# A three-part transformer kernel: first part reordered, and idle stretches of the matrix engine filled with transposes of the identity

### What does this kernel compute?

```python
x  = L0_attn_x
xn = _layernorm(x)                       # mean and variance over the 128 channels
# 1. patch attention: 16 heads of 8 channels, in groups of 20 tokens taken with stride 2
x_pad = concat([xn, zeros]); qkv = x_pad[:, PATCH_INDEX] @ Wqkv.T
attn  = softmax(q @ k.T * 8**-0.5); x_pad[PATCH_INDEX] = attn @ v
y1 = x_pad[:, :2048] @ Wout.T + bout
# 2. two layers of windowed attention (8 heads of 64, window 64, looks one window back) and a gated FFN
for l in range(2):
    h = shift_token(t)                   # upper 64 channels come from the token before
    q, k, v = split(h @ wqkv[l])
    q = l2norm(q) * q_scale[l]; k = l2norm(k) * k_scale[l]     # t / clip(norm(t), 1e-12)
    q, k = rotary_xpos(q, k)             # tables of cos and sin, with a scale by position
    t = t + local_attention(q, k, v) @ wo[l]
    h = layernorm(shift_token(t)) * ln_g[l] + ln_b[l]
    a, g = split(h @ w1[l] + b1[l]); t = t + (a * gelu(g)) @ w2[l] + b2[l]
out = x + y1 + t
```

### What was edited?

Ten edits, all in the order of the lists or in small additions:

1. VectorE normalises spans 2 and 3 before the patch steps, and no longer in steps 0 and 1.
2. GpSimd waits for all 16 normalised tiles before it scales the first table.
3. GpSimd's list is reordered: the split of wqkv goes between the tables; `split_first(2)` and `(3)` move from the loop of layer 0 (behind tiles 1 and 3) to the first part; the split of w1's second layer moves between `sum_rotated(0)` and `scale_rotated(0)`.
4. ScalarE rounds wqkv in patch steps 0 and 1 (before: 2 and 3) and the shifted input in steps 2 to 5 (before: 3 to 6).
5. ScalarE makes the inverse deviations of spans 2 and 3 before it copies span 1 (before: after it).
6. ScalarE squares tile 0 after the copy of the last patch probabilities (before: ahead of it), and tile 1 in the loop after `take_k(0)` (before: ahead of the loop). VectorE sums the squares of tile 1 in the loop too.
7. The floor on the sum of squares is a `tensor_reduce` with maximum over pairs (the sum, a constant) instead of a `tensor_scalar`, in all 32 tiles. The constant is written once by a GpSimd memset.
8. TensorE gets 16 transposes of the identity ahead of the first input transpose.
9. TensorE gets 12 of them between the turned patch outputs and the projection of tile 1.
10. TensorE gets 8 of them ahead of, and 8 behind, the turning of q and k of tile 0.

```diff
-        ss = sb("ss", [P, 2 * HEADS])
+        ss_pair = sb("ss_pair", [P, 2 * HEADS, 2])
+        ss = ss_pair[:, :, 0]
...
+        idle_ps = bank(3)
...
+            pool.memset(ss_pair[:, :, 1], NORM_FLOOR_SQ).then_inc(zeroed, 1)
...
-            pool.wait_ge(scale_in, 32)
-            for table, table_in in ((cos_w, cos_in), (sin_w, sin_in)):
+            def scale_table(table, table_in):
...
-            split_wqkv(0)
-            split_first(0)
-            pool.wait_ge(masks_in, 16)
-            pool.tensor_copy(masks[:], masks_f).then_inc(masks_done, 1)
-            split_first(1)
-            pool.wait_ge(w1_in, 16)
-            for other in range(LAYERS):
+            def split_w1(other):
...
+            pool.wait_ge(scale_in, 32)
+            pool.wait_ge(xn_done, TILES)
+            scale_table(cos_w, cos_in)
+            split_wqkv(0)
+            scale_table(sin_w, sin_in)
+            split_first(0)
+            split_first(1)
+            pool.wait_ge(masks_in, 16)
+            pool.tensor_copy(masks[:], masks_f).then_inc(masks_done, 1)
+            split_first(2)
+            split_first(3)
+            pool.wait_ge(w1_in, 16)
+            split_w1(0)
...
                         sum_rotated(n + 1)
+                        if n == -1:
+                            split_w1(1)
+                            pool.wait_ge(w1_split, 2 * LAYERS)
                         scale_rotated(n + 1)
...
-                    if layer == 0 and t in (1, 3):
-                        split_first(2 + t // 2)
-                        pool.wait_ge(h_split, 3 + t // 2)
...
+            def keep_busy(count):
+                for _ in range(count):
+                    pe.transpose(idle_ps[:, 0:P], ident, ident)
...
                     pe.wait_ge(const_in, 16)
+                    keep_busy(16)
                     turn_input(0)
...
             turn_patch_out(0)
+            keep_busy(12)
             project_qk(0, 1)
...
                         project_v(n + 1)
+                        if n == -1:
+                            keep_busy(8)
                         turn(n + 1, 0, t == -1)
                         turn(n + 1, 1, t == -1)
+                        if n == -1:
+                            keep_busy(8)
...
                 if t in (2, 3):
                     take_input(t)
-                    if t == 2:
+                if t in (0, 1):
+                    if t == 0:
                         act.wait_ge(wqkv_in[0], 16)
-                    round_part(0, (t - 2) * W_PART)
-                if 3 <= t < 3 + SPANS:
-                    round_first(t - 3)
+                    round_part(0, t * W_PART)
+                if t in (2, 3, 4, 5):
+                    round_first(t - 2)
...
-                    take_input(1)
                     input_rstd(2)
                     input_rstd(3)
-                if t == A_STEPS:
-                    norms(0)
+                    take_input(1)
 
             over_patches(act, patch_step, in_front)
+            norms(0)
             inverse_norms(0)
-            norms(1)
...
-                    if there(t + 2) and not is_at(t, -1):
+                    if there(t + 2) and (layer == 0 or t >= 0):
                         norms(n + 2)
...
-                if t in (0, 1):
-                    normalize_input(t + 2)
...
-                dve.tensor_scalar(ssc[:], ss[:], NORM_FLOOR_SQ, None, ALU.max).then_inc(ss_done, 1)
+                dve.tensor_reduce(ssc[:], ss_pair[:], AX.X, ALU.max).then_inc(ss_done, 1)
...
                     input_stats(3)
+                    normalize_input(2)
+                    normalize_input(3)
```

More of the change, by code:

```diff
@@ L445, in shift_input @@
                              xin[64:P, g * WIDE:(g + 1) * WIDE]).then_inc(xs_in[g], 16)
-            sp.wait_ge(zeroed, 8)
+            sp.wait_ge(zeroed, 9)
             shift_input(0)
@@ L953, in _ @@
             act.preload_act_table_set("natural_log_exp_and_others")
-            act.wait_ge(zeroed, 8)
+            act.wait_ge(zeroed, 9)
             def input_rstd(g):
@@ L1259, in in_front @@
                     input_stats(3)
+                    normalize_input(2)
+                    normalize_input(3)
                     dve.wait_ge(const_in, 16)
                     dve.wait_ge(a_ones_done, 2)
+                    dve.wait_ge(zeroed, 9)
             over_patches(dve, patch_step, in_front)
@@ L1272, in _ @@
             put_patches(1)
-            sum_squares(1)
             for layer in range(LAYERS):
```

5 lines of the change are left out of this document (2 added, 3 removed).

### What did one profiled run look like?

One profiled execution on the slowest core, in us unless ns is written; L12 is line 12 of the kernel. 1 busy time (PEld: TensorE's weight loads), 2 busy tenths in 40 slices (PEclk: granted clock), 3 DMA queues, 4 the chain that ended last, 5 costly groups with the idle time before them and its releaser, 6 DMA issues. The chain is left out here.

```text
span 404.8 us, 10584 instructions
## 1 busy us (share of the span) xinstructions
PE 353.8 (87%) x3911; PEld 270.3 (67%) x3943; DVE 280.8 (69%) x478; ACT 288.7 (71%) x878; POOL 255.3 (63%) x236
## 2 busy tenths in 40 slices
PE   1748578999999999987799677999999999988995
PEld 1636456887888888755456355888888888755562
DVE  3876657788877877647768556877877877465363
ACT  2625238988999999974374687898998898874630
POOL 2656766998998888833025569888888888520000
PEclk9968869999999999998999989999999999999999
DMA  6953231223223222210500012322222222200001
GB/s 212 352 110 104 80 117 40 48 61 72 54 60 75 55 59 67 62 33 8 215 0 2 0 39 53 73 54 62 61 65 62 68 59 60 62 15 6 26 26 53
DMA packets 35298, 27.63 MB, mean 68 GB/s; under 512 B 19077, under 2 KB 29231, under 8 KB 34735
## 3 DMA queue, kind: packets, MB, share of 16 engines
q1 hardware_dynamic: 34959, 26.49, 24.9%
q10 hardware_dynamic: 288, 0.46, 0.4%
HBM read 9.64 MB, written 1.05 MB: 26 GB/s over the span
## 5 line engine op out<-in xcount | busy, mean ns | idle before, releaser
L1073 ACT ACTIVATE probs<-ps,neg_max 128x128 f32<-128x128 f32 x256 | 89.8, 377 | 6.9 <-DVE neg_max L1278 5.9
L598 POOL TENSOR_TENSOR qkn<-work 128x512 f32<-128x512 f32 x64 | 80.5, 1280 | 10.3 <-PE ps L790 3.8
L606 POOL TENSOR_TENSOR qkn<-qkn,rnorm 128x512 f32<-128x512 f32 x64 | 65.4, 1043 | 25.7 <-ACT rnorm L1027 25.7
L612 POOL TENSOR_TENSOR probs_n<-probs,row_inv 128x512 f32<-128x512 f32 x64 | 66.5, 1040 | 20.3 <-DVE row_inv L1283 17.7
L1073 ACT ACTIVATION_READ_ACCUMULATOR probs<-ps,neg_max 128x1 f32 x256 | 55.4, 216 | 0.0
L1020 ACT ACTIVATE work<-ps 128x1024 f32<-128x1024 f32 x32 | 32.8, 1025 | 25.7 <-DVE work L1234 15.3
L1278 DVE TENSOR_REDUCE neg_max<-ps 128x4 f32<-128x512 f32 x64 | 41.0, 681 | 9.9 <-PE ps L806 9.9
L187 PE MATMUL ps<-wqkv_hi,h_hi 128*128 128x512 f32 x96 | 43.1, 449 | 0.0
L1234 DVE TENSOR_TENSOR work<-ps,cos_w 128x1024 f32<-128x1024 f32 x32 | 39.0, 1220 | 2.9 <-PE ps L189 2.3
L1224 DVE TENSOR_REDUCE ss<-work 128x16 f32<-128x1024 f32 x32 | 38.8, 1212 | 3.1 <-ACT work L1020 2.8
L820 PE MATMUL ps<-small,probs_n 128*128 128x128 f32 x256 | 35.8, 280 | 4.8 <-POOL probs_n L612 2.7
(11 more groups left out here) (127 smaller groups left out, 736.2 us busy)
## 6 DMA issues: line engine op xcount, KB each, us to landing
v_off<-v_tok SPq DMA_DIRECT2D x64, 128.0 KB, 2.3
k_t<-k_t SPq DMA_DIRECT2D x30, 128.0 KB, 2.2
cos_w<-in_cos_t SPq DMA_DIRECT2D x2, 1024.0 KB, 7.4
sin_w<-in_sin_t SPq DMA_DIRECT2D x2, 1024.0 KB, 9.4
x_shift<-x SPq DMA_DIRECT2D x64, 32.0 KB, 1.8
x_raw<-in_x SPq DMA_DIRECT2D x4, 256.0 KB, 4.5
x<-xin SPq DMA_DIRECT2D x8, 128.0 KB, 5.3
out<-o_t SPq DMA_DIRECT2D x4, 256.0 KB, 2.3
```

Source lines behind the costliest of these rows:

```text
L598: pool.tensor_tensor(to, first, second[:, :, ::-1, :], ALU.add).then_inc(rot_summed, 1)
L606: pool.tensor_tensor(of, of, rnorm[:, part * HEADS:(part + 1) * HEADS].unsqueeze(2) .broadcast_to([P, HEADS, DH]), ALU.mult).then_inc(rot_ ...
L612: pool.tensor_tensor(probs_n[:, 4 * g:4 * g + 4, :], probs[:, 4 * g:4 * g + 4, :], row_inv[:, 4 * g:4 * g + 4].unsqueeze(2).broadcast_to([ ...
L1073: e = act.activation(probs[:, k, :], s_ps[g][:, cw * P:(cw + 1) * P], ACT.Exp, bias=neg_max[:, k:k + 1], accum_out=row_sum[:, k:k + 1])
```

### How fast was the old version?

| | us |
|---|---|
| runs of the kernel before | 405.74, 406.12, 406.98 (median 406.12) |
| the profiled execution | 406.56 |
| its span on the core | 404.8 |
| TensorE busy | 353.8 |
| VectorE busy | 280.8 |
| ScalarE busy | 288.7 |
| GpSimd busy | 255.3 |

### Did it help?

Faster: a run takes 1.1% less time than it did.

The changed kernel took 402.01 us (median of four runs, 401.52 to 402.23), beside 406.21 us for the kernel before (four runs, 405.74 to 406.98). The ratio is 0.9893, with a 95% interval of 0.9875 to 0.9911. So it is faster by 4.2 us, 3.6 to 5.1 by the interval. The forecast was 398.3 us with a range that ended at 401.6: the direction was right, and the gain was only a little over half of the 7.8 us that I had added up.

What follows compares the result with a forecast made beforehand. TensorE was taken to bound the kernel. Gains of 3.7 + 3.2 + 0.9 = 7.8 us off the profiled 406.56 gave 398.8, forecast as a median of 398.3 us, range 395.2 to 401.6.

Steps and rivals of the forecast that it cites:

- Part 2: Patch step 2's scores to tile 0's first projection: 3.7 us per step, 2.1 us clock price; cumulative gain 3.7 us.
- Part 4: Loop, scores of tile 1 to tile 6: 38.1 us instead of 39.05, gain 0.9; front fillers held off the path.
- Part 3: Tile 0's first projection to tile 1's scores: 20.2 us instead of 23.37, gain 3.2 us.
- C: Rival, first part: the wait is only handed on, by GpSimd's copies or its late list; about 402 us, chance 0.10.
- A: Rival, first part: the clock never falls, gain there 5.8 us, in all 9.9; 396.2 us, chance 0.20.
- B: Rival: clock falls once more between the first 8 fillers and tile 0's scores; 400.3 us, chance 0.23.
- D: Rival, every tile: the floor as a reduction over pairs costs too much, slower; 408 us and up, chance 0.03.

Runs made afterwards that it cites:

- edits 1 and 2 alone: Kernel before with only VectorE's normalisations of spans 2 and 3 ahead of the patches and GpSimd's wait for them; 403.3 us, ratio 0.9932.
- after again: The changed kernel, unchanged, profiled a second time; 403.76 us, one run.
- before again: The kernel before, unchanged, profiled a second time; 405.46 us, one run.
- small fillers: Changed kernel plus 5 and 6 identity matmuls of 32 columns where TensorE waits for ScalarE in patch steps 0 and 1; 402.11 us, ratio 0.9903.
- edit 2 alone: Kernel before with only GpSimd's added wait for the 16 normalised tiles before it scales the tables; 402.82 us, ratio of nine runs 0.991.
- early w1 half: Changed kernel with GpSimd's split of w1's second layer ahead of tile 0's rotation sum; 400.89 us, ratio 0.983 without one run.
- no fillers, early w1 half: Changed kernel without its identity transposes and with the split of w1's second layer ahead of tile 0's rotation sum; 400.0 us, ratio 0.9842.
- no fillers, early w1, later loads: Changed kernel without identity transposes, with w1's second-layer split ahead of tile 0's sum and weight loads 16 us later; 401.32 us, ratio 0.9887.
- the later loads: Changed kernel with the loads of w_o, w_out, w2 and the vectors issued behind all four input shifts and w1's load; 401.26 us, ratio 0.9889.
- edit 7 alone: Kernel before with only the floor as a reduction over pairs; 408.73 us, ratio of the eight runs below 410 us 1.0003.

### Why was the prediction wrong, step by step?

The profiled execution (401.52) missed the sum's 398.8 by 2.7 us: 1.1 ahead of T0, 0.6 between T0 and M1 and 1.2 behind M6, less 0.1 won between M1 and M6 (the rest is rounding).

**What held.** GpSimd's tables as the cause of the long normalisations, 0.34 us each without them (0.35 predicted); the floor at 0.19 us (0.2); GpSimd with 3.09 us to spare in front of tile 0's sum (2.5 to 4); its scaling 11.37 us behind T0 (11.3); M1 to M6 in 37.97 us (38.1).

**The step that failed: Part 2, the list of step 2.** I had S2 at 21.4 and T0 at 38.8, with 2.1 us for the clock as the only term above full speed. They came at 22.05 and 39.89. At full speed T0 would have been 36.7 by the sum, and steps 2, 3 and what follows took just 3.70, 3.70 and 7.86 us where nothing disturbed them (without the fillers, and with edits 1 and 2 alone). In after, step 2 to step 3 took 5.81 us: 3.70, the stand-still's 1.43, and 0.68 for the clock. Step 3 to step 4 had 0.44 for the clock, and step 1 to step 2 had 1.5. That is 2.6 us for the clock, where I took 2.1. Against this, S2 would have been at 20.5 at full clock and not at 21.4. So 38.8 + 1.43 + 0.5 - 0.9 = 39.8, which is the 39.89. The clock and the start were each out by under a microsecond, and partly cancelled, by luck; for TensorE's supply of instructions I had no term at all. The start was better than predicted only because the clock rose early in that execution (Part 4 below). "Behind 19.4 TensorE's list runs nearly without a gap" was the sentence that failed.

What TensorE stands for can be read from the records of the instruction queue, q8 on the page, with 32 packets of 16 KB in the whole execution and four or five in the first 60 us. In all nine stand-stills of 0.16 us and more that eight of the thirteen profiles have, TensorE starts again 1.34 to 1.60 us after the end of a q8 packet, the first or the third:

| profile | q8 packet ends | TensorE starts again |
|---|---|---|
| after | 24.86 | 26.29 |
| after again | 25.63 | 27.12 |
| before again | 39.92 | 41.36 |
| small fillers | 24.49 | 25.83 |
| edit 2 alone | 24.19 | 25.79 |
| edit 2 alone | 35.26 | 36.65 |
| early w1 half | 35.01 | 36.46 |
| no fillers, early w1 half | 26.58 | 27.96 |
| no fillers, early w1, later loads | 38.03 | 39.48 |

And it stands at fixed places of its list. Counted over TensorE's matmul records from the start, 218 or 219 of them lie ahead of the first place and 466 or 467 ahead of the second, in all nine cases. Without fillers these are the seventh record of a projection in step 2 and the third record of the turning of step 6. The 16 front transposes put them 15 records earlier in the program's own list, to the weighing in step 2 (after, after again) and to step 6's scores (the early w1 half), and 22 further records put the first one another 22 earlier. TensorE passes the two places 26 times in the thirteen profiles. Where it does not stand, it comes there 1.40 us or more behind the end of the packet, once 1.22 (in before, after 0.10 us of idleness); it never comes sooner. So it has most likely come to the end of the instructions that it holds, and goes on when the next ones are there; no run changed the packets themselves. In before TensorE reached the first place at 29.91, 5.3 us behind the packet: the 4.44 us wait and the half clock had hidden the supply, and it became the next thing in the row when they went. Fillers are not its cause, since it is there without them; they only move its place.

What decides when a packet is fetched is open. With the later loads the first packet ended 1.4 us earlier than in after (23.44), which speaks for the data transfers that share the engines with it. But with the loads where they were it ended at 23.58 in the kernel with the early w1 half, and in the kernel with all three edits the third packet was late all the same.

**Part 3, mis-sized by 0.6.** T0 to M1 is 20.80 instead of 20.2: 0.3 ahead of tile 0's scores (without the fillers these start 12.72 behind T0, as predicted), 0.3 from tile 0's own stretch (7.79 instead of 7.5). Its statement on w1 was right: the half in GpSimd's gap costs. Moving it out, where 1.9 was the figure, saved 1.0 beside the fillers and 1.9 without them (20.54 to 18.64); in both pairs one of the two profiles has a fall of the clock in that stretch.

**Part 4, the front fillers: not off the path.** The prediction took them to be, since the first patch maximum waits for VectorE's normalisations. But those wait in turn for ScalarE's inverse deviations, which stand behind its masked copies of what TensorE projects first. After, then after again:

```profile
7.40 0.66 PE L670 MATMUL ps<-small,xn_tok 128*128 128x128 f32 x4 [0.31 <-DVE xn_tok L1268]
```

```profile
7.44 1.12 PE L670 MATMUL ps<-small,xn_tok 128*128 128x128 f32 x4
...
13.88 2.79 DVE L1268 TENSOR_SCALAR xn_tok<-x_raw,mv,rstd 128x128 f32<-128x128 f32 x8 [0.68 <-ACT rstd L984]
16.59 0.48 DVE L1210 TENSOR_REDUCE a_max<-ps 128x16 f32<-128x320 f32 x1
```

In after the clock was up from 6.64 on and the first transposes took 0.66 us instead of 1.08; in after again, the same kernel, it rose at 12.76, the normalisations began 1.3 us later, and S2 came 1.2 us later. Of the seven profiles with after's lists up to S2, with or without the fillers, S2 follows the moment at which the clock rises: 6.64, 7.66, 9.48, 12.76, 12.77, 13.10 and 13.30 us give 22.05, 22.18, 22.89, 23.22, 23.25, 23.41 and 23.46. With the front fillers it rose before 10 us in three profiles of five; in the eight without them never before 12.6. "TensorE: Matmul & The Clock Gate" of the Trainium skill, section "What's actually happening", has activity release a throttle that is there by default; by that rule these three traces agree. So the front fillers can bring S2 up to 1.2 us forward, in some executions only, and in after the stand-still took that back.

**The loop behind tile 6, taken as unchanged.** It gave back 1.2 us, 0.97 of them between M16 and M18. In both profiles of before the clock falls once there, at 234.5 and 233.3. In ten of the eleven profiles of changed kernels it falls twice, 13.7 us apart, even where nothing but the first part differs (edit 2 alone: 18.78 us; edits 1 and 2: 18.72). In the eleventh, without fillers, it falls once, and the stretch takes 17.89. So the price, about 0.9 us, goes with the second fall. An earlier first part is not its condition: with edit 7 alone M16 comes at 235.13, later than in before, and there are two. The one difference that shows is when the first fall begins, 0.06 and 0.20 us behind M16 in the two profiles of before and 0.33 to 1.00 in the ten. That may be chance of the execution; the runs do not decide it. Ahead of both falls TensorE was idle for the larger part, in after 0.69 and 1.36 us busy of 3.41:

```profile
225.10:228.51 3.41, 0.69 (x9) 0.26 (x8) 1.41 (x2) 3.37 (x6) 2.48 (x2) 1.00 0.00 0
238.75:242.16 3.41, 1.36 (x8) 0.83 (x7) 1.90 (x4) 2.84 (x16) 3.41 (x4) 1.00 0.18 41
```

**The rivals.** C had the number, 402, and not the mechanism: GpSimd had time to spare, and its copies held VectorE for 0.6 us in all. A needed a clock that never falls; it fell between 16.8 and 26.3 us in each of the eleven profiles of changed kernels. B's fall, between the first 8 fillers and tile 0's scores, came in neither profile of after, and in that with the small fillers at 53.6. After again had another one, at 40.1 to 43.5, and its T0 to M1 is 0.96 us longer. The floor at 0.19 us rules D out (by its own figures 0.57 us would have given 407.3, not 408).

**The scatter.** The differences between kernels of one family are as small as those between executions of one kernel. M1 to M31 by the number of falls of 3.4 us in it: 284.57 us with one (before again), 284.45 to 286.02 with two (four profiles), 285.96 to 286.09 with three (three), 286.81 to 288.05 with four (three), 288.47 and 288.68 with five. About 1 us for each. All of them lie between M15 and M18, in layer 0's FFN and at the start of layer 1; none fell from M1 to M15 or from M18 to M31, in any profile. Before ran in 404.15 to 408.43 us in eleven runs beside the last experiments, and its mean granted clock went with it (0.975 at 404.15, 0.962 at 408.43). What the change gave over its single wait (edit 2 alone, 0.991) is not told apart from nothing by these runs.

### What carries over to other kernels?

When a long wait of the bounding engine goes, list what ran in its shadow, and the engine's own supply of instructions with it: a row with "issue" in the middle of a loop is worth a look at the instruction queue's packets. Before a reordering of ten edits, try the one wait that keeps the disturbing engine away. Work that only fills gaps needs a run without it, since here its removal cost nothing that the runs can tell. And before explaining a difference of 1%, profile either kernel twice: here the two second profiles were 1.7 us apart where the first two were 5.0.

### What did the runs show of the hardware that was not expected?

- TensorE stood for 0.16 to 2.62 us in mid-loop, behind 218 or 219 and behind 466 or 467 of its matmul records, and started again 1.34 to 1.60 us after a 16 KB packet of the instruction queue had ended.
- GpSimd's 2.35 us multiplications made VectorE's `tensor_scalar` of 128x128 6.7 times as long (7.46 against 1.12 us for four): three of the four took 2.43 to 2.46 us each and ended 0.08 us behind a multiplication's end, and the one ahead of the first multiplication took 0.36.
- Between M15 and M18 the granted clock fell to 0.50 for 3.4 us at a time, one to five times (6.8 us counted as two), at places that differ from one execution of the same kernel to the next, and each fall cost about 1 us.
- The moment at which the clock first rose, 6.64 to 13.30 us, differed between executions of one kernel too, and in the seven profiles with after's lists there S2 moved with it, from 22.05 to 23.46.
- Matmuls of the identity did not keep the clock up from there on: with small ones added at 16 to 19 us the fall there was gone, and three others came behind it.
